# GNN plus expert FFN: the first stage reordered, W loaded by column halves, rows centred ahead of their inverse deviation

**Trace summary.** The page is one execution under the profiler, slowest core; times in us unless marked ns, Lnnn a source line. Parts: engine busy times, 40 slices in busy tenths (PEclk is TensorE's granted clock), DMA queues, the critical chain, the costliest instruction groups (busy, mean ns, idle before and its releaser), DMA issues.

```text
span 154.1 us, 2651 instructions
## 1 busy us (share of the span) xinstructions
PE 140.5 (91%) x973; PEld 121.8 (79%) x973; DVE 110.6 (72%) x255; ACT 55.5 (36%) x115; POOL 40.4 (26%) x67
## 2 busy tenths in 40 slices
PE   7969999999997939999998998999999999999930
PEld 7957883788897928878886998989898998989710
DVE  0955989666749973479998726699999979776610
ACT  3263364611142573022122203327374562726000
POOL 7362150300004100022544530000523616342040
PEclk9965999999999986999999999999999999999997
DMA  4999999999800000085122131885989989310001
GB/s 106 214 316 364 236 344 388 387 385 386 305 32 0 4 2 0 4 328 217 37 55 61 54 87 52 259 295 170 398 244 360 346 315 386 140 63 27 4 32 50
DMA packets 14485, 28.70 MB, mean 186 GB/s; under 512 B 1991, under 2 KB 2195, under 8 KB 14340
## 3 DMA queue, kind: packets, MB, share of 16 engines
q1 hardware_dynamic: 12450, 25.80, 49.8%
q0 software_dynamic: 1760, 2.58, 5.4%
q10 hardware_dynamic: 258, 0.10, 0.3%
HBM read 23.78 MB, written 5.51 MB: 190 GB/s over the span
## 4 chain that ended last, share of the span: by engine, by line
PE 69%; DVE 18%; DMA 3%; issue 3%; POOL 2%; ACT 1%; SPq 1%; DVEq 0%; POOLq 0%
PE pair L1339 19%; PE pair L1130 13%; PE pair L1300 6%; PE pair L1360 5%; PE pair L1362 5%; PE pair L1361 5%; PE pair L1228 4%; DMA rows<-in_x_dram 3%; PE pair L1199 3%; DVE ring_xs L756 3%; DVE wexp_xsT L776 3%; PE pair L1096 2%; DVE rows L845 2%; DVE stats L848 2%; PE pair L1326 2%
## 5 line engine op out<-in xcount | busy, mean ns | idle before, releaser
L1339 PEld LDWEIGHTS pair<-wexp_xsT,w_sb 128*128 128x128 f32 x256 | 29.6, 192 | 1.1 <-issue 0.6
L1339 PE MATMUL pair<-wexp_xsT,w_sb 128*128 128x128 f32 x256 | 29.8, 275 | 0.5 <-DVE flags L925 0.5
L494 POOL DMA_INDIRECT out_dram<-ring_xs x8 | 15.7, 1967 | 43.2 <-DVE ring_xs L972 43.2
L756 DVE TENSOR_TENSOR ring_xs<-iota_b,key_d 125x1260 bf16<-125x1260 bf16 (+3 forms) x32 | 22.7, 759 | 3.7 <-PE pair L1199 3.3
L1228 PE MATMUL pair<-hx,wt_fill 125*125 125x265 f32 (+1 forms) x100 | 24.6, 405 | 0.2 <-DVE wt_fill L766 0.2
L1228 PEld LDWEIGHTS pair<-hx,wt_fill 125*125 125x125 f32 x100 | 19.5, 199 | 3.6 <-DVE wt_fill L766 0.3
L1130 PE MATMUL pair<-wg,xnT 128*125 128x256 f32 (+1 forms) x80 | 21.9, 424 | 0.0
L909 DVE TENSOR_TENSOR w_lo<-w_sb,w_hi 128x2048 fp32r<-128x2048 f32 x8 | 18.3, 2289 | 2.6 <-ACT w_hi L620 2.6
L620 ACT CAST w_hi<-w_sb 128x2048 fp32r<-128x2048 f32 x8 | 15.1, 1897 | 12.2 <-PE pair L1362 12.2
L1130 PEld LDWEIGHTS pair<-wg,xnT 128*125 128x125 f32 x80 | 15.8, 207 | 3.8 <-issue 0.9
L1199 PEld LDWEIGHTS pair<-ring_xs 125*126 125x126 bf16 x194 | 12.4, 138 | 4.6 <-DVE wt_fill L766 2.3
(11 more groups left out here) (149 smaller groups left out, 195.3 us busy)
## 6 DMA issues: line engine op xcount, KB each, us to landing
w_sb<-in_L_ffn_W_dram SPq DMA_DIRECT2D x16, 1024.0 KB, 11.4
xs_dram<-wt_fill SPq DMA_DIRECT2D x1, 2068.0 KB, 15.2
ring_xs<-xs_dram SPq DMA_DIRECT2D x8, 258.5 KB, 4.7
ring_xs<-in_L_ffn_b_dram SPq DMA_DIRECT2D x1, 2048.0 KB, 7.4
rows<-in_x_dram SPq DMA_DIRECT2D x5, 224.0 KB, 8.6
wg<-in_L_gnn_W_dram SPq DMA_DIRECT2D x2, 512.0 KB, 7.5
wt_fill<-in_L_gnn_b_w_dram SPq DMA_DIRECT2D x1, 250.0 KB
rows<-in_x_dram SPq DMA_DIRECT2D x1, 130.0 KB
```

Source lines behind the costliest of these rows:

```text
L494: pool.indirect_dma_start(out=out, out_offset=bass.IndirectOffsetOnAxis(ap=xs[:, e, TOK:TOK + 1].bitcast(U32), axis=0), in_=xs[:, e, 0:D], ...
L756: ins = nc.vector.tensor_tensor(to[:, :, c0:c0 + w].rearrange("p c (w t) -> p c w t", t=2), iota_b[0:CH, i0:i0 + w].rearrange("p (w t) -> ...
L1339: last = nc.tensor.matmul(to, w1_sb[:, e % WBUF, k, f * 128:(f + 1) * 128], xsT[:, e % 2, k, :], start=(k == 0), stop=(k == KB - 1))
```

**Old kernel.**

| what | value |
|---|---|
| median of 3 runs | 157.19 us (156.32 to 160.15) |
| the profiled execution, its own time | 155.8 us |
| its span in the trace | 154.1 us |
| PE busy | 140.5 us (91%) |
| DVE busy | 110.6 us (72%) |
| ACT busy | 55.5 us (36%) |
| POOL busy | 40.4 us (26%) |
| mean granted TensorE clock | 0.962 |

**Computes.**

```python
def _layernorm(x, axis=-1, eps=1e-05):
    m = jnp.mean(x, axis=axis, keepdims=True)
    v = jnp.var(x, axis=axis, keepdims=True)
    return (x - m) / jnp.sqrt(v + eps)
...
        h = nodes @ W + b_w
        s_dst = h @ a[:D_OUT]
        s_src = h @ a[D_OUT:]
        e = jax.nn.leaky_relu(s_dst[dst] + s_src[src] + b_a, negative_slope=SLOPE)
        w = jnp.exp(e)
        denom = jax.ops.segment_sum(w, dst, num_segments=N)
        alpha = w / denom[dst]
        out = jax.ops.segment_sum(alpha[:, None] * h[src], dst, num_segments=N)
...
    x = x + _L0_gnn_ref(_layernorm(x, axis=-1), edge_index, L0_gnn_W, L0_gnn_b_w, L0_gnn_a, L0_gnn_b_a)
    x = x + _L0_ffn_ref(_layernorm(x, axis=-1)[None], L0_ffn_Wr, L0_ffn_br, L0_ffn_W1, L0_ffn_b1, L0_ffn_W2, L0_ffn_b2)[0]
```

**Patch.** ScalarE now writes (mean - x) as soon as VectorE has the mean; the copy of the turned block gives the sign back, and the inverse deviation is multiplied in where a projection is evicted, together with the bias. W is loaded in two column halves. The order of the ten projections, of the turns and of the counts on TensorE is written out by hand, with seven dummy matmuls (`keep_busy`, 128 x 128) in it. `s_dst`, repeated over the partitions, is read from PSUM by `leaky`, and only its scaled copy is made. Evictions, `leaky` and the small transfers have new places.

```diff
@@ -41,4 +41,2 @@
 NBAT = -(-NCH // BAT)
-PROJECT_AT = {0: ((1, 0),), 1: ((2, 0),), 2: ((3, 0),), 3: ((4, 0),), 4: ((4, 1),)}
-SPREAD_AT = 4
 EARLY_AGG = (152,) * NB
@@ -46,8 +44,6 @@
 BEFORE_ORDER = 5
-STATS_AT = {0: 2, 1: 3, 2: 4}
-EVICT_AT = {0: (0,), 1: (1,), 2: (2,), 6: (3,), 7: (4,), 8: (5,), 9: (6,), 10: (7,), 11: (8,), 13: (9,)}
-SMALL_AFTER = 9
-LEAKY_AT = {13: (0, 1), 14: (2, 3), 15: (4,)}
-WEIGH = {15: (0, 1, 2, 3, 4)}
-WEIGHED = sum(len(w) for w in WEIGH.values())
+EVICT_AT = {3: (0, 1), 9: (2,), 10: (3,), 11: (4,), 12: (5,), 13: (6,)}
+SMALL_AFTER = 10
+STATS_AT = {1: 2, 2: 3, 4: 4}
+W_TURNS = (2, 3, 0, 1)
 RB = 8
@@ -114,3 +110,2 @@
         diag = diag_tile[:, 0:N].rearrange("p (k n) -> p k n", k=NB)
-        sd_all = diag_tile[:, 0:N]
         sd_low = sb("sd_low", [BP, N])
@@ -217,6 +212,5 @@
         bad_sum = pb[0][0:1, 200:201]
-        h_bank = [pb[1], pb[2], pb[3]]
-        sdst_bank = pb[6]
-        sdst_last = pb[7][:, 0:BP]
-        count_bank = [pb[4], pb[5], pb[0], pb[1], pb[2], pb[3], pb[4]]
+        h_bank = [pb[1], pb[2], pb[4]]
+        sdst = pairs[3][0:BP, :, :].rearrange("p b n -> p (b n)")[:, 0:N]
+        count_bank = [pb[3], pb[5], pb[0], pb[1], pb[2], pb[4], pb[3]]
         gen_bank = pb[4]
@@ -259,2 +253,3 @@
         xn_ready = sem("xn_ready")
+        mean_ready = sem("mean_ready")
         var_ready = sem("var_ready")
@@ -345,3 +340,3 @@
 
-        HALVES = [(0, 1), (1, 1), (2, 1), (3, 1), (0, 0)] + [at for q in sorted(PROJECT_AT) for at in PROJECT_AT[q]]
+        HALVES = [(0, 1), (1, 1), (0, 0), (1, 0), (2, 0), (3, 0), (4, 0), (2, 1), (3, 1), (4, 1)]
 
@@ -360,5 +355,5 @@
             load_x(1)
-            for k in range(2):
-                sp.dma_start(wg[:, 2 * k:2 * k + 2, H0:H0 + D],
-                             w_gnn[k * 256:(k + 1) * 256, :].rearrange("(k p) n -> p k n", p=128)).then_inc(wg_loaded[k], 16)
+            for t in (1, 0):
+                sp.dma_start(wg[:, :, H0 + t * HALF:H0 + (t + 1) * HALF],
+                             w_gnn[:, t * HALF:(t + 1) * HALF].rearrange("(k p) n -> p k n", p=128)).then_inc(wg_loaded[t], 16)
             for b in range(2, NB):
@@ -367,2 +362,3 @@
             sp.dma_start(br_bc[:, :], b_r.partition_broadcast(BP)).then_inc(br_loaded, 16)
+            sp.dma_start(ba_bc[:, :], b_a.partition_broadcast(BP)).then_inc(ba_loaded, 16)
             sp.dma_start(b1_rows[:, :], b1.rearrange("e (k p) -> (e k) p", p=128)).then_inc(b1_loaded, 16)
@@ -438,8 +434,6 @@
                 pool.wait_ge(var_ready, b + 1)
-                link(nc.gpsimd.tensor_tensor(rstd1[:, b:b + 1], vare[:, 0, b:b + 1], minus_half[:, :], ALU.pow))
-                nc.gpsimd.tensor_scalar(shift1[:, 0, b:b + 1], mv[:, b, 0:1], rstd1[:, b:b + 1], -1.0, ALU.mult,
-                                        ALU.mult).then_inc(rstd_ready, 1)
+                nc.gpsimd.tensor_tensor(rstd1[:, b:b + 1], vare[:, 0, b:b + 1], minus_half[:, :], ALU.pow).then_inc(rstd_ready, 1)
 
-            inv_std(0)
-            inv_std(1)
+            for b in range(3):
+                inv_std(b)
             pool.wait_ge(ba_loaded, 16)
@@ -447,3 +441,3 @@
             nc.gpsimd.tensor_scalar(ba_part[:, 1:2], ba_bc[:, :], SLOPE, None, ALU.mult).then_inc(ba_parts_made, 1)
-            for b in range(2, NB):
+            for b in range(3, NB):
                 inv_std(b)
@@ -455,2 +449,3 @@
             nc.gpsimd.tensor_scalar(minus_br[:, :], br_bc[:, :], -1.0, None, ALU.mult).then_inc(minus_br_made, 1)
+            pool.wait_ge(rstd_ready, NB)
             link(nc.gpsimd.tensor_tensor(std1[:, :], vare[:, 0, :], rstd1[:, :], ALU.mult))
@@ -525,6 +520,7 @@
 
-            def normalise_block(b):
-                act.wait_ge(rstd_ready, b + 1)
-                nc.scalar.activation(xn[:, b, :], rows[:, b, 0:D], ACT.Identity, bias=shift1[:, 0, b:b + 1],
-                                     scale=rstd1[:, b:b + 1]).then_inc(xn_ready, 1)
+            def centre(b):
+
+                act.wait_ge(mean_ready, b + 1)
+                nc.scalar.activation(xn[:, b, :], rows[:, b, 0:D], ACT.Identity, bias=mv[:, b, 0:1],
+                                     scale=-1.0).then_inc(xn_ready, 1)
 
@@ -533,4 +529,5 @@
                 act.wait_ge(xn_turned, b + 1)
-                nc.scalar.copy(xnT[:, :, b * BP:(b + 1) * BP],
-                               turn_bank[b % 2][:, 0:KB * BP].rearrange("p (k n) -> p k n", k=KB)).then_inc(xnT_ready, 1)
+                nc.scalar.activation(xnT[:, :, b * BP:(b + 1) * BP],
+                                     turn_bank[b % 2][:, 0:KB * BP].rearrange("p (k n) -> p k n", k=KB), ACT.Copy,
+                                     scale=-1.0).then_inc(xnT_ready, 1)
 
@@ -539,3 +536,3 @@
                 act.wait_ge(w_turned, j + 1)
-                nc.scalar.copy(w_turn[:, j, :], w_turn_bank[j % 2][:, :]).then_inc(w_turn_copied, 1)
+                nc.scalar.copy(w_turn[:, W_TURNS[j], :], w_turn_bank[j % 2][:, :]).then_inc(w_turn_copied, 1)
 
@@ -556,3 +553,2 @@
 
-            act.dma_start(ba_bc[:, :], b_a.partition_broadcast(BP)).then_inc(ba_loaded, 16)
             act.wait_ge(keys_turned, 1)
@@ -560,4 +556,7 @@
                            key_bank[0:CH, 0:2 * NCH].rearrange("q (s h p) -> q s h p", s=2, h=2)).then_inc(keys_copied, 1)
+            centre(0)
             act.wait_ge(keys_copied, 1)
             nc.scalar.copy(key_d[0:CH, 0, :, :], keyT[0:CH, 0, :].unsqueeze(2).to_broadcast([CH, NCH, 2])).then_inc(src_paired, 1)
+            copy_xnT(0)
+            centre(1)
             act.wait_ge(cols_turned, 1)
@@ -566,17 +565,19 @@
             nc.scalar.copy(wr_sb[:, :, :], wrT_ps.rearrange("p (e k) -> p k e", e=NE)).then_inc(wr_copied, 1)
-            normalise_block(0)
-            normalise_block(1)
-            copy_xnT(0)
             copy_xnT(1)
-            normalise_block(2)
             copy_w_turn(0)
             copy_w_turn(1)
-            copy_xnT(2)
+            centre(2)
             copy_w_turn(2)
             copy_w_turn(3)
-            normalise_block(3)
+            copy_xnT(2)
+            centre(3)
             fill_bias()
-            copy_xnT(3)
-            normalise_block(4)
             copy_wx()
+            copy_xnT(3)
+            act.wait_ge(wx_done, 1)
+            nc.scalar.copy(wg[:, :, SD:SD + NCAT], wx_ps.rearrange("p (k c) -> p k c", k=KB)).then_inc(wx_copied, 1)
+            act.wait_ge(b1_turned, 1)
+            nc.scalar.copy(b1T[:, :], b1_ps).then_inc(b1_copied, 1)
+            centre(4)
+            copy_xnT(4)
             act.wait_ge(key_d_made, 1)
@@ -588,7 +589,2 @@
                                          accum_out=bad[0:CH, 2 * i + t:2 * i + t + 1]).then_inc(bad_made, 1)
-            act.wait_ge(wx_done, 1)
-            nc.scalar.copy(wg[:, :, SD:SD + NCAT], wx_ps.rearrange("p (k c) -> p k c", k=KB)).then_inc(wx_copied, 1)
-            copy_xnT(4)
-            act.wait_ge(b1_turned, 1)
-            nc.scalar.copy(b1T[:, :], b1_ps).then_inc(b1_copied, 1)
             act.wait_ge(consts_made, IDENTITY)
@@ -607,5 +603,3 @@
             act.wait_ge(sdst_done, 1)
-            for to, slope in ((sd_low, SLOPE), (sd_all, 1.0)):
-                nc.scalar.activation(to[:, 0:4 * BP], sdst_bank[0:BP, 0:4 * BP], ACT.Copy, scale=slope)
-                nc.scalar.activation(to[:, 4 * BP:N], sdst_last[0:BP, :], ACT.Copy, scale=slope).then_inc(sd_ready, 1)
+            nc.scalar.activation(sd_low[:, :], sdst, ACT.Copy, scale=SLOPE).then_inc(sd_ready, 1)
             for k in range(NB):
@@ -711,3 +705,4 @@
                 link(nc.vector.bn_stats(stats[:, b % 2, :], rows[:, b, 0:D]))
-                link(nc.vector.bn_aggr(mv[:, b, :], stats[:, b % 2, :]))
+                nc.vector.bn_aggr(mv[:, b, :], stats[:, b % 2, :]).then_inc(mean_ready, 1)
+                dve.wait_ge(mean_ready, b + 1)
                 nc.vector.tensor_scalar(vare[:, 0, b:b + 1], mv[:, b, 1:2], EPS, None, ALU.add).then_inc(var_ready, 1)
@@ -774,4 +769,4 @@
 
-                dve.wait_ge(sd_ready, 2)
-                nc.vector.scalar_tensor_tensor(wexp[:, k, 0:N], sd_all, hx[:, k, SS_HIGH:SS_HIGH + 1], sd_low[:, :],
+                dve.wait_ge(sd_ready, 1)
+                nc.vector.scalar_tensor_tensor(wexp[:, k, 0:N], sdst, hx[:, k, SS_HIGH:SS_HIGH + 1], sd_low[:, :],
                                                ALU.add, ALU.max).then_inc(leaky_made, 1)
@@ -783,8 +778,9 @@
                 dve.wait_ge(h_done, i + 1)
+                dve.wait_ge(rstd_ready, b + 1)
                 if i == 0:
                     dve.wait_ge(bias_loaded, 16)
-                elif i == 4:
+                elif i == 2:
                     dve.wait_ge(bias_made, 1)
-                nc.vector.tensor_tensor(hx[:, b, at], h_bank[i % 3][0:BP, 0:at.stop - at.start], bias[:, at],
-                                        ALU.add).then_inc(h_copied, 1)
+                nc.vector.scalar_tensor_tensor(hx[:, b, at], h_bank[i % 3][0:BP, 0:at.stop - at.start], rstd1[:, b:b + 1],
```

(150 more changed lines are left out.)

**Effect.** New time over old: 0.9489, so faster.

The changed kernel takes 148.49 us (median of 4 runs, 148.38 to 148.90) against 157.69 us of the kernel before (4 runs, 156.32 to 160.15). The ratio is 0.9489, with a 95% interval of 0.9448 to 0.9529: faster by about 5%. The profiled executions differ by less than the medians: 155.8 and 148.38 us, spans of 154.1 and 146.6 us. The runs of the kernel before lie almost 4 us apart, those of the changed kernel 0.5 us.

What follows compares the result with a forecast made beforehand. TensorE was taken as the limit from first projection (12.09 us) to first aggregation (57.23 us); 2.2 + 0.7 + 2.6 + 0.5 - 1.0 = 5.0 us gained, nearly all reaching the end, gave 152.2 us, range 149.8 to 156.0.

Steps and rivals of the forecast that it cites:

- the sum on record: Whole kernel: 2.2 + 0.7 + 2.6 + 0.5 - 1.0 = 5.0 us gained, nearly all reaching the end.
- Direction and place: Gains from ahead of the first projection to the first aggregation, nearly all reaching the end; faster by over 2%, chance 0.68.
- The way to the other side: Hand-made order stalls TensorE at late evictions and leaky, losing the gain to idle time and lower clock: 158.5 us; slower, 0.06.
- The start 2.2 us earlier: Ahead of first projection: GpSimd's 0.76 and 0.93 us leave the path, projecting before block 1's turn gives about 0.5 us.
- The dummies win back 0.7 us of the clock at the first two projections: First two projections, 5.41 us at mean clock 0.70: dummy matmuls may win back 0.7 of a possible 1.5 us.
- TensorE is the limit from the first projection to the first aggregation: From 12.09 to 57.23 us TensorE was taken as the limit, late at both ends.
- The idle time of 2.6 us ahead of the aggregation goes: Before first aggregation: leaky after batch 6, while TensorE has three projections and nine batches of counts, removes 2.6 us idle.
- The clock of 0.84 at the first aggregations costs 0.5 us: At the first aggregations, 6.14 us long, the granted clock of 0.84 should rise, gaining another 0.5 us.
- Seven dummies and new waits, 1.0 us: Cost on TensorE: seven dummy matmuls, waits for the last diagonal before the repeat and last eviction before bank 3; 1.0 us.

**Why the prediction was right on the direction and wrong on the size.**

The main cause of the measured outcome, the largest that a run took away, is the new order of the work on TensorE behind the start, worth 3.1 us. It counts the first batches of edges early, between the turns, so that the ring of one-hots never stops VectorE for long, and leaves projections to be done while VectorE makes the attention weights. With the counts moved back behind the projections, and the evictions with them, the kernel took 151.75 us instead of 148.49 us, and the first aggregation started at 54.65 instead of 51.58 us; with only the last three projections moved ahead of the repeat of `s_dst`, the stretch from first projection to first aggregation grew by 0.8 us. The other two causes are the earlier start, with the full clock at the first projections (2.5 us at the first aggregation where the old start was put back and the clock fell, about 0.5 us in all where it held), and the full clock at the first aggregations (1.65 us between the two kernels, 1.5 us with dummy matmuls alone). Between the two traces the full clock at both places makes 1.62 + 1.65 = 3.27 us, as much as the order, but the new order also removes the wait behind which the clock fell the second time. The parts were measured one at a time, and they need not add up. The new order alone in the kernel before was not run. W in column halves was put back only together with the rest of the old start, and `leaky` reading PSUM and the places of the small transfers were not tested at all.

Point by point, against the sum on record of 5.0 us (152.2 us, range 149.8 to 156.0):

- Direction and place were right: faster by over 2% was given the highest chance, and 7.15 us of the profiled span's 7.5 us are gained by the end of the first aggregations. They reached the end whole, as said. The way to the other side, stalls at the late evictions and at leaky, did not come: TensorE waited 0.5 us once for an eviction and never for leaky.
- The start 2.2 us earlier: measured 2.12 us (12.09 to 9.97 us). The size was right, the reason partly. It was put down to GpSimd's 0.76 and 0.93 us, but with the rows scaled by the inverse deviation ahead of the turn again, the first projection came only 0.24 us later and the first aggregation 0.62 us later. The rest came with the new order of the start, which projects ahead of the router sum and of block 1's turn, and those 0.79 and 0.48 us then stand behind it. With the whole old start the first projection came at 13.01 us, 3.0 us later, and the kernel took 150.31 us.
- The dummies win back 0.7 us of the clock at the first two projections: measured 1.62 us (5.41 to 3.79 us). But that TensorE is the limit from the first projection to the first aggregation was not so in every execution. The kernel before with dummies alone had a full clock there, and its first aggregation started at 57.32 us, against 57.23 us. VectorE's first eviction waited for the broadcast bias until 16.85 us, with the statistics of block 3 behind it, and TensorE waited 1.17 us for that block. In the trace of the kernel before that eviction began at 15.66 us, 1.3 us earlier, so how much of the clock's gain arrives hangs on when this transfer lands. The changed kernel evicts after the fourth one-hot batch, at 18.32 us, so that its full clock counted.
- The idle time of 2.6 us ahead of the aggregation goes: TensorE's waits from the first projection to the first aggregation fell from 1.0 + 0.2 + 2.2 + 0.2 us to 0.7 + 0.5 us, 2.4 us less. The size was right; the explanation, leaky covered by three projections, carries only 0.8 us. The counts ahead, which the prediction did not weigh, carry 3.1 us.
- The clock of 0.84 at the first aggregations costs 0.5 us: this is the term that was mis-sized most. They took 6.14 us before and 4.49 us after, 1.65 us. The mean over 10 us had hidden that the clock was at 0.50 just while they ran; the same row held the size, since 0.16 of 10 us is 1.6 us. With nothing but dummies in the kernel before, those in the wait ahead of the aggregations among them, these took 4.66 us, and that 1.5 us is all that the profiled run gained; over all runs the median fell from 156.77 to 154.98 us, and the fastest run from 155.74 to 152.53 us.
- Seven dummies and new waits, 1.0 us: the waits are 1.2 us and already counted above; the dummies cost 0.8 us, by the trace without them, and four runs without them were not faster (149.46 us).

With the measured sizes: 2.12 + 1.62 + 2.4 + 1.65 - 0.79 - 0.48 - 0.2 (the repeat in six pieces) = 6.3 us, of 7.15 us; 0.8 us is not assigned to a term. So the step that failed is the price of the low clock: its two terms were put at 0.7 + 0.5 = 1.2 us and measured 1.62 + 1.65 = 3.27 us. The charge of 1.0 us for dummies and waits is already inside the start and the waits above. In its place stand 1.47 us of work that moved behind the first projection or grew (0.79 + 0.48 + 0.2), which the sum did not name.

Beyond the profiled difference of 7.4 us the medians differ by 9.2 us; by the ratio of 0.9489 it is about 8 us. The kernel before took 156.32 to 160.15 us in its first four runs and 155.74 to 158.52 us in the next thirteen, and its profiled run, of 155.8 us, was among the shortest; the changed kernel stays within 0.5 us. The range on record ended at 149.8 us, since it took the sum as the middle and allowed only 2.4 us below it, with little room for a spread that the three times before already showed. A part of that spread goes with the clock. Of the twenty later runs of the kernel before, the six with a mean granted clock of 0.962 to 0.966 took 155.74 to 156.70 us, and the eight with 0.944 or 0.945 took 156.77 to 159.25 us. It is not all of it: with dummies added, runs of that kernel at the same mean clock of 0.982 took 153.72 and 158.12 us. The landing of the bias, 1.3 us apart in two traces, is a second candidate. The rest stays open.

**What to carry to other kernels.**

When two engines feed each other through a ring, place the consumer's first work as early as its inputs allow, and put work without a reader nearby where the consumer would wait; the same instructions in another order were worth 3 us here. Look at the granted clock in stretches of 1 us right behind every wait of TensorE of 2 us, not as a mean of 10 us: what runs there pays the wait a second time. And check what a faster stage would next wait for, in every engine's program order, before a gain there is counted: an eviction behind a late DMA held back statistics that had nothing to do with it. One trace is one execution: before a gain is called worth nothing, see whether a transfer landed late in just that one.

**What the runs showed of the hardware that was not expected.**

- The granted clock can fall while TensorE is busy all the time by the records. With the old start put into the changed kernel it went to 0.50 from about 10.1 to 13.5 us, with PE busy for 1.00 of 1.00 us in every stretch from 8 to 15 us; the work ahead was turns and matmuls of 4 and 8 columns, with four dummies among them. Without dummies and with 0.48 us of idle time between 8 and 9 us, the changed kernel stayed at 1.00 in its profiled run.
- Executions of the same kernel differ: 148.95 to 151.15 us for the old start, 147.87 to 150.13 us without dummies, 148.38 to 148.90 us with both the new start and the dummies. The Trainium skill's page "TensorE: Matmul & The Clock Gate" (Part 1) says that the phase of the activity monitor makes the same kernel's warm-up vary from run to run. The next point agrees for the first microseconds. For the old start the mean granted clocks agree too (0.996 in the fastest run, 0.980 in the slowest two); without dummies they do not tell the runs apart (0.982 to 0.985).
- The clock is low at the start of each trace, though its rows read 1.00 there. With the old start, the dummies' weight loads of 128 x 128 took 333 ns where the granted clock was 0.50 (10.7 to 11.8 us) and 192 ns where it was 1.00 (8.3 to 9.0 us). The same loads at the beginning take 333 ns too and then 192 ns. The step comes before 4 us in the trace of the kernel before with dummies, between 4.2 and 4.9 us in the changed kernel, near 5.4 us in the kernel before, and not by 6.3 us in two other traces, where TensorE came to the keys 0.6 us late.
- The broadcast of a 2 KB bias row to 125 partitions, 250 KB in all, landed 11.5 us after its issue, behind the loads of the rows and W, in the kernel before with dummies. In the trace of the kernel before, issued 0.1 us earlier, it let the eviction start 1.3 us sooner.
